# Group moments and spectral constants kept in SBUF between stages, eight x1 tiles handed over in SBUF, and a small copy moved from VectorE to ScalarE

## The chip, the core and the metric

The kernel runs on one core of one Trainium2 chip. The metric is the device time of one execution in microseconds; lower is better. Before the change three runs gave 4649.01, 4662.29 and 4662.36 us, so the median is 4662.29 us.

## The reference

Input `x` is 16 samples of 32 channels of 256 x 256 in f32. Two pre-activation layers follow each other:

```python
# layer 0: three 3x3 convolutions with weights mixed per sample from 4 experts
x = x + conv3(conv2(conv1(_gn(x))))      # mixing coefficients: softmax of a small MLP on the mean of _gn(x)
# layer 1: a spectral convolution on the middle 64 x 64 modes of a Hartley transform
x = x + L1_conv(_gn(x), weight, bias)
#   X = dht2d(x)[..., 96:160, 96:160]; even and odd parts times weight and flipped weight, summed over 32 channels
#   out = dht2d(zero-padded total, inverse) + bias
```

`_gn` is a group norm with 16 groups of 2 channels, and it needs the mean and variance of each group over the whole image. The result of layer 0 is called x1 here.

## The kernel before, in words

The program is four blocks that run one after the other. Each block has its own instruction streams for the five engines, and all engines meet at its end before the next block's first instruction.

1. **Convolutions** (`build_convs`): a software pipeline over 16 samples and 33 row blocks each. The x1 result goes to DRAM in tiles and its moments go to the tile `mv1` (mean and variance of each partition for each sample). After the loop the sync engine (SP), which issues nearly all DMAs, stores the last rows (`x<-out_D`, L284), then stores `mv1` to a DRAM scratch (L286), and then waits for all outstanding transfers.
2. **Forward transform** (`build_forward`): SP loads the spectral constants (`f_cst`, L922) and the moments (`f_mv`, L923), and then the first four x1 tiles (`f_xt`, L926, 1 MB each: 4 channels of one sample). TensorE, VectorE (DVE) and GpSimd turn the moments into scales (L970 to L1082). Then 16 samples x 8 groups of 4 channels run in a pipeline whose order is written out by hand. In the code `hi` (L1142) is ScalarE's (ACT) f16 high half of a tile, two instructions; `lo` (L1090) is DVE's low half, two instructions; `over_h` (L987 to L989) is TensorE's transform along one axis, into a pair of PSUM banks that groups of even or odd number use in turn; `take_y` copies its result to SBUF: one column per channel into `y_mid` (L1101) and the rest into `y` (L1103, two instructions); `over_w` (L998) is the transform along the other axis; `take_f` (L1153 to L1155) copies that out on ScalarE. `middle` (L1006) transforms `y_mid` once a sample. In step g ScalarE runs `hi` of group g+3 and then `take_f` of group g-1; DVE runs `lo` of group g+2 and then `take_y` of group g. SP loads a tile as soon as `lo` has read the tile four groups earlier in the same buffer; every second sample it also stores the modes, 2 x 4 DMAs of 256 KB (L937).
3. **Mixing** (`build_mix`): the modes times the spectral weight. The change does not touch it.
4. **Inverse** (`build_inverse`): the t2 tiles are zeroed (L1453, L1454), the mixed modes of the sample are spread into them, TensorE does the two transforms per channel (L1398, L1413), and DVE adds bias and x1 (L1468) into `i_ot`. SP loads four x1 tiles ahead of the loop (L1371). In the loop it stores a result tile (L1379) and loads the x1 tile four groups ahead (L1384) as soon as a group of 4 channels is done.

Of the kernel before, what the change touches and what calls it, by code (L numbers as in the profile page):

```python
# [22 lines left out]
P = 128  # L23
C = 32
IMG = 256
# [36 lines left out]
def build_convs(nc, x, w_c1, w_c2, w1, w2, w3, mode_w, turned_d, consts, x1d, stats1_d, S):  # L62
# [4 lines left out]
    with ExitStack() as ctx:  # L67
# [26 lines left out]
        taps = sb("taps", [P, 3, 3, 5, C])  # L94
# [14 lines left out]
        mv1 = sb("mv1", [P, S, 2])  # L109
# [17 lines left out]
        first = sb("first", [P, 8, 512 * 4])  # L127


        spare = first[:].rearrange("p a b -> p (a b)")  # L130
        w_rows = spare[:, 0:C * (M + 1)].rearrange("p (o x) -> p o x", o=C)
        w_cols = [spare[:, 2048 * (2 + i):2048 * (3 + i)].rearrange("p (x o) -> p x o", o=C) for i in range(2)]
# [26 lines left out]
            coeff_ready, stored_stats = (  # L159
                sem(n) for n in ("mean_ready", "gm_ready", "e_ready", "stq_ps", "stq_ready", "gap_ready", "hid_ps",  # L160
                                 "hid_ready", "log_ps", "lg_ready", "exp_ready", "coeff_ready", "stored_stats"))
# [9 lines left out]
        def _(sp):  # L171
# [5 lines left out]
            for i in range(4):  # L177
                sp.dma_start(first[:, 2 * i:2 * i + 2, :],
                             x[0].rearrange("c (r h) w -> (c r) (h w)", r=4)
                             [:, 4096 * i:4096 * (i + 1)].rearrange("p (a b) -> p a b", a=2)).then_inc(first_in[i], 16)  # L180
# [104 lines left out]
            sp.wait_ge(bn1_aggr, S)  # L285
            sp.dma_start(stats1_d, mv1[:]).then_inc(stored_stats, 16)  # L286
# [8 lines left out]
            sp.wait_ge(stored_stats, 16)  # L295
# [172 lines left out]
        def _(dve):  # L468
# [11 lines left out]
            link(nc.vector.memset(taps[:], 0.0))  # L480
# [23 lines left out]
            def first_stats(k):  # L504

                if k % 8 == 0:
                    dve.wait_ge(first_in[k // 8], 16)
                return nc.vector.bn_stats(bn0[:, k, :], first[:, k // 4, (k % 4) * 512:(k % 4 + 1) * 512])
# [353 lines left out]
def build_forward(nc, x1d, stats_d, spec, f_d, fm_d, turned_d, wt, S):  # L862
# [9 lines left out]
    with ExitStack() as ctx:  # L872
# [3 lines left out]
        cst = sb("cst", [P, NSPEC])  # L876
# [5 lines left out]
        mv = sb("mv", [P, S, 2])  # L882
# [13 lines left out]
        xt = [sb(f"xt{i}", [P, 4, 2 * IMG]) for i in range(NX)]  # L896
# [10 lines left out]
        here, pch, dch, pw, sp_ready, now_ready, prep, norm_ready, rs_ready = (  # L907
            sem(n) for n in ("here", "pch", "dch", "pw", "sp_ready", "now_ready", "prep", "norm_ready", "rs_ready"))
        x_here = [sem(f"x_here{i}") for i in range(NX)]

        hi_ready, lo_ready, y_ps, y_ready, f_ps, f_ready = (
            sem(n) for n in ("hi_ready", "lo_ready", "y_ps", "y_ready", "f_ps", "f_ready"))
# [7 lines left out]
        @block.sync  # L920
        def _(sp):
            sp.dma_start(cst[:], spec).then_inc(here, 16)  # L922
            sp.dma_start(mv[:], stats_d).then_inc(here, 16)  # L923

            def load(s, g):
                sp.dma_start(xt[g % NX][:], xv[s, :, 4 * g:4 * g + 4, :]).then_inc(x_here[g % NX], 16)  # L926
# [12 lines left out]


            def sample(s, n, q=None):
                for g in range(8):
                    sp.wait_ge(lo_ready, 2 * n + (2 * (8 + g - NX) + 2))
                    load(s, g)
                    if isinstance(s, int) and s == 1:
                        some_weights(g)
                    if g in (4, 7) and q is not None:
                        store(g // 7, q, n + (3, 7)[g // 7])

            def some_weights(g):  # L950
                load_weights(sp, turned_d, g // 4, g % 4, wt[g // 4], w_here)

            for k in range(1, NS):
                sample(k, (k - 1) * 8)
            with sp.Fori(0, S // NS - 1) as q:
                for k in range(NS):
                    sample(sp.snap(q * NS + (NS + k)), sp.snap(q * (NS * 8) + (NS + k - 1) * 8), None if k else q)
            store(0, S // NS - 1, (S - 1) * 8 + 3)
            store(1, S // NS - 1, (S - 1) * 8 + 7)
            for b in range(NX):  # L960
                sp.wait_ge(x_here[b], 16 * 2 * S)
            for half in range(2):
                sp.wait_ge(f_out[half], 64 * (S // NS) + 1)
            sp.wait_ge(mid_out, 16 * S + 1)
            sp.wait_ge(w_here, 2 * W_DMAS + 32)

        @block.tensor
        def _(pe):
            pe.wait_ge(here, 32)
# [7 lines left out]
            def over_h(g, n):  # L977

                buf, xb = g % 2, g % NX
                pe.wait_ge(lo_ready, n * 2 + 2)  # L980
                pe.wait_ge(y_ready, n + 1)
                for c in range(4):
                    for wc in range(2):
                        dst = b1[buf][:, wc, c * NH:(c + 1) * NH]
                        for a in range(2):
                            cols = slice(a * IMG + wc * P, a * IMG + (wc + 1) * P)
                            nc.tensor.matmul(dst, xh[xb][:, c, cols], wave[:, 0, a], start=(a == 0), stop=False)  # L987
                            nc.tensor.matmul(dst, xh[xb][:, c, cols], wave[:, 1, a], start=False, stop=False)
                            last = nc.tensor.matmul(dst, xl[xb][:, c, cols], wave[:, 0, a], start=False, stop=(a == 1))  # L989
                last.then_inc(y_ps, 1)  # L990
# [12 lines left out]
            def middle(s):  # L1003
                pe.wait_ge(mid_ready, s + 1)
                for wc in range(2):
                    last = nc.tensor.matmul(bs[0][0:C, 0:MW2], y_mid[:, wc, :], part_w(0, wc), start=(wc == 0), stop=(wc == 1))  # L1006
                last.then_inc(mid_ps, 1)
# [22 lines left out]
        def _(dve):  # L1030
# [10 lines left out]
            for counter in (f_ps, f_ready, y_ready):  # L1041
                dve.sem_inc(counter, 2)
# [3 lines left out]
            dve.wait_ge(here, 32)  # L1046
# [46 lines left out]
            def take_y(g, n, s):  # L1093
# [40 lines left out]
        def _(act):  # L1134
# [9 lines left out]

            def take_f(g, n, q, e):
# [11 lines left out]
            def sample(s, q, e, last):  # L1157
# [7 lines left out]
                for g in range(9):  # L1165
# [161 lines left out]
def build_inverse(nc, t_d, x1d, back, bias_bc, out_d, S):  # L1327
# [12 lines left out]
    with ExitStack() as ctx:  # L1340
# [8 lines left out]
        xt = [sb(f"xt{i}", [P, 4, 2 * IMG]) for i in range(NB)]  # L1349
# [14 lines left out]
        def _(sp):  # L1364
            def load_t(s):
                for h in range(2):
                    sp.dma_start(tt[h * M:(h + 1) * M], tv[s, :, 16 * h:16 * h + 16, :]).then_inc(t_here, 16)  # L1367
# [5 lines left out]
            def sample(s, n0, last):  # L1373
                for g in range(8):
                    if g == 1:
                        sp.wait_ge(t2_ready[1], 2 * S + 1 if last else sp.snap(s * 2 + 3))
                        load_t(0 if last else sp.snap(s + 1))
                    sp.wait_ge(o_ready, n0 + (4 * g + 4 + O_READY))  # L1378
                    sp.dma_start(ov[s, :, 4 * g:4 * g + 4, :], ot[g % NB][:]).then_inc(gone[g % NB], 16)  # L1379
                    if last and g >= 8 - NB:  # L1380
                        continue
                    at = s if g < 8 - NB else sp.snap(s + 1)
                    k = 4 * ((g + NB) % 8)
                    sp.dma_start(xt[g % NB][:], xv[at, :, k:k + 4, :]).then_inc(x_here[g % NB], 16)  # L1384
# [65 lines left out]
        def _(dve):  # L1450
# [8 lines left out]
            with dve.Fori(0, S) as s:  # L1459
                n0 = dve.snap(s * C)  # L1460
                for c in range(C):
# [6 lines left out]
                    nc.vector.scalar_tensor_tensor(ot[b][:, c % 4, :], ob[c % 4][:], bias_bc[:, c:c + 1], xt[b][:, c % 4, :],  # L1468
# [4 lines left out]
def build(nc, x, w_c1, w_c2, weight1, weight2, weight3, mode_w, bias, consts, spec, out):  # L1473
# [4 lines left out]
    x1_stats = scratch("x1_stats", [P, S, 2])  # L1478
# [3 lines left out]
    build_convs(nc, x, w_c1, w_c2, weight1, weight2, weight3, mode_w, turned, consts, x1, x1_stats, S)  # L1482
    with ExitStack() as ctx:

        sb = lambda name, shape: ctx.enter_context(nc.sbuf_tensor(name, shape, f32))
        back, bias_bc = sb("i_back", [P, 2 * IMG]), sb("i_bias_bc", [P, C])
        with ExitStack() as inner:

            wt = [inner.enter_context(nc.sbuf_tensor(f"m_wt{i}", [P, ROWS, M * C], f32)) for i in range(2)]
            build_forward(nc, x1, x1_stats, spec, modes, middle, turned, wt, S)  # L1490
            build_mix(nc, modes, middle, turned, mixed_modes, wt, back, bias_bc, spec, bias, S)
        build_inverse(nc, mixed_modes, x1, back, bias_bc, out, S)
# [20 lines left out]
```

## Time and profile before

| what | value |
|---|---|
| median of 3 runs | 4662.29 us |
| the profiled execution's own time | 4660.41 us |
| its span | 4658.6 us |
| convolutions | about 0 to 3309 us |
| forward transform, with its start | about 3309 to 3798 us |
| mixing | about 3798 to 3957 us |
| inverse | about 3957 to 4659 us |

The page gives busy time, waits and a chain for the whole span, but the four blocks have different limits, so each is read by itself: the table of stretches first, then the instructions in order of time where one block gives way to the next, then the waits of the block in question. The blocks' borders in the table are read from the timeline: the convolutions' last DVE work ends at about 3309 us, the first `hi` of the forward block starts at 3341 us, its last copy ends before 3798 us, and the first DMA of the inverse is issued at 3956 us.

### The profile page before, as it was taken

What the parts mean: (1) busy time and instruction counts of PE and PEld (TensorE: products, weight loads), DVE (VectorE), ACT (ScalarE), POOL (GpSimd) and SP (SyncE); (2) the same over time, 40 slices, a digit from 0 to 9 for tenths busy, and PEclk for the clock granted to TensorE, in tenths of its full rate; (3) what the DMA queues carried; (4) which work ended last, traced back from release to release, by engine and by line L of the source; (5) the groups of instructions that cost most, each with busy time, mean ns of one, the idle gap of its engine ahead of it and who ended that gap; (6) DMA issues with size and microseconds to landing.
All of it is one profiled execution on the core that took longest, in us unless ns stands there. A gap on an engine that the chain in (4) does not pass through costs nothing. (4 is left out here: it accounts for less than half of the span.)

```text
span 4658.6 us, 121027 instructions
## 1 busy us (share of the span) xinstructions
PE 4301.7 (92%) x40114; PEld 2663.6 (57%) x40114; DVE 2841.4 (61%) x4570; ACT 3286.9 (71%) x6225; POOL 1676.7 (36%) x1955
## 2 busy tenths in 40 slices
PE   4999999999999999999999999999677878999998
PEld 2544545454444544544444454545477777888887
DVE  4656556565655656555565655656589975555555
ACT  3877878787787878778787787878578876333333
POOL 4454554545455454554545455454300000000000
PEclk9999999999999999999999999999899989999999
DMA  5877777777777777777787777777799978999999
GB/s 143 194 180 173 191 189 179 175 193 176 183 183 190 179 177 189 178 180 193 171 196 176 175 190 185 181 177 193 235 365 346 340 273 355 388 406 403 402 401 377
DMA packets 676835, 1092.21 MB, mean 234 GB/s; under 512 B 117520, under 2 KB 548400, under 8 KB 616560
## 3 DMA queue, kind: packets, MB, share of 16 engines
q1 hardware_dynamic: 675952, 1090.82, 81.3%
q14 instruction: 92, 0.75, 0.1%
q8 instruction: 23, 0.38, 0.0%
q10 hardware_dynamic: 768, 0.26, 0.0%
HBM read 763.44 MB, written 327.43 MB: 234 GB/s over the span
## 5 line engine op out<-in xcount | busy, mean ns | idle before, releaser
L370 PE MATMUL bank<-ring_B,w_now 128*64 128x512 f16 (+1 forms) x14283 | 3097.3, 377 | 82.8 <-ACT ring_B L312 32.2
L370 PE MATMUL bank<-ring_A,w_now 128*64 128x512 f16 (+1 forms) x14283 | 3097.2, 377 | 0.0
L370 PEld LDWEIGHTS bank<-ring_B,w_now 128*64 128x64 f16 x14283 | 1537.1, 109 | 1560.8 <-ACT ring_B L310 68.7
L370 PEld LDWEIGHTS bank<-ring_A,w_now 128*64 128x64 f16 x14283 | 1537.4, 109 | 10.4
L308 ACT COPY ring_B<-ring_A 64x516 f32<-64x516 f32 x1590 | 988.2, 622 | 581.6 <-DVE ring_A L603 508.6
L603 DVE SCALAR_TENSOR_TENSOR ring_A<-bank,ring_A 128x512 f16<-128x512 f32 (+1 forms) x1027 | 696.2, 678 | 1103.3 <-ACT ring_A L438 1089.5
L310 ACT COPY ring_B<-ring_A 64x516 f32<-64x516 f32 x1059 | 658.5, 622 | 12.3
L438 ACT ACTIVATE ring_A<-bank 128x512 f16<-128x512 f32 (+1 forms) x1027 | 597.3, 582 | 31.9 <-PE bank L370 28.0
L761 POOL TENSOR_TENSOR ring_A<-xn,ring_A 128x512 f16<-128x512 f32 x515 | 582.5, 1131 | 94.6 <-POOL xn L759 91.7
L1468 DVE SCALAR_TENSOR_TENSOR i_ot<-i_ob,i_bias_bc,i_xt 128x512 f32<-128x512 f32 x512 | 361.1, 746 | 298.6 <-DMA i_xt<-x 221.0
L1413 PE MATMUL i_ob<-i_back,i_u 128*128 128x256 f32 x2048 | 529.6, 381 | 13.3 <-DVE i_ot L1468 12.0
L1439 ACT COPY i_u<-i_ub 128x256 f32<-128x256 f32 x512 | 190.5, 372 | 444.1 <-PE i_ub L1398 444.1
L1413 PEld LDWEIGHTS i_ob<-i_back,i_u 128*128 128x128 f32 x2048 | 386.8, 190 | 76.8 <-ACT i_u L1439 18.8
L758 POOL TENSOR_SCALAR ring_A<-x_in_B,norm_now 128x512 f16<-128x512 f32 x224 | 172.7, 771 | 696.0 <-DMA x_in_B<-in_x 490.5
L758 POOL TENSOR_SCALAR ring_A<-x_in_A,norm_now 128x512 f16<-128x512 f32 x240 | 185.1, 771 | 641.8 <-DMA x_in_A<-in_x 494.7
L1090 DVE SCALAR_TENSOR_TENSOR f_xl<-f_xt,f_scale_now,f_xh 128x1024 f16<-128x1024 f32 x256 | 316.4, 1277 | 46.5 <-ACT f_xh L1142 44.7
L1142 ACT ACTIVATE f_xh<-f_xt,f_scale_now 128x1024 f16<-128x1024 f32 x256 | 278.8, 1148 | 80.7 <-DMA f_xt<-x 43.6
L1398 PE MATMUL i_ub<-i_back,i_t 128*128 128x256 f32 x1026 | 306.4, 381 | 12.2 <-ACT i_t L1445 12.2
L998 PE MATMUL f_b<-f_cst,f_y 128*128 128x130 f32 x1024 | 156.0, 297 | 88.4 <-DVE f_y L1103 88.3
L987 PE MATMUL f_b<-f_wave,f_xh 128*128 128x65 f16 x2048 | 214.2, 199 | 7.4 <-issue 7.4
L311 ACT COPY ring_B<-ring_A 64x258 f32<-64x258 f32 x531 | 216.1, 407 | 6.2
L1398 PEld LDWEIGHTS i_ub<-i_back,i_t 128*128 128x128 f32 x1026 | 195.7, 191 | 39.0 <-ACT i_t L1445 12.4
(160 smaller groups left out, 4429.9 us busy)
## 6 DMA issues: line engine op xcount, KB each, us to landing
f_xt<-x SPq DMA_DIRECT2D x128, 1024.0 KB, 7.2
i_xt<-x SPq DMA_DIRECT2D x128, 1024.0 KB, 16.8
out<-i_ot SPq DMA_DIRECT2D x128, 1024.0 KB, 14.3
st_in_A<-in_x SPq DMA_DIRECT2D x65, 1024.0 KB, 7.5
st_in_B<-in_x SPq DMA_DIRECT2D x65, 1024.0 KB, 7.7
x_in_A<-in_x SPq DMA_DIRECT2D x324, 192.0 KB, 3.9
res_A<-in_x SPq DMA_DIRECT2D x324, 192.0 KB, 5.2
res_B<-in_x SPq DMA_DIRECT2D x324, 192.0 KB, 5.0
```

The lines of the kernel that those rows point to most:

```text
L308: engine(v(b, 1, s0, 2), v(a, 0, s0, 2))
L310: return engine(v(b, 0, s0, 2), v(a, 1, s0 - 1, 2))
L370: last = nc.tensor.matmul(dst[64 * half:64 * half + 64, 0:nb * IMG], w_now[n][:, w, 64 * dx:64 * dx + 64], r[side][:, kind, s0:s0 + nb, dx ...
L438: last = nc.scalar.activation(dst, src[:, b * IMG:(b + k) * IMG].rearrange("p (b w) -> p b w", b=k), ACT.Copy, scale=sc)
L603: last = nc.vector.scalar_tensor_tensor(at(1), src[:, b * IMG:(b + k) * IMG].rearrange("p (b w) -> p b w", b=k), sc, at(0), ALU.mult, ALU. ...
L758: nc.gpsimd.tensor_scalar(hi, src, norm_now[:, 0:1], norm_now[:, 1:2], ALU.mult, ALU.add).then_inc(hi_ready[0], 1)
L761: nc.gpsimd.tensor_tensor(lo, xn[:], hi, ALU.subtract).then_inc(lo_ready[0], 1)
L1090: nc.vector.scalar_tensor_tensor(part(xl[g % NX]), part(xt[g % NX]), scale_now[even][:, ch:ch + 1], part(xh[g % NX]), ALU.mult, ALU.subtra ...
L1142: nc.scalar.activation(part(xh[g % NX]), part(xt[g % NX]), ACT.Copy, scale=scale_now[even][:, ch:ch + 1]).then_inc(hi_ready, 1)
L1398: nc.tensor.matmul(ub[c % 2][:, 0:IMG], t2[c // 16][:, c % 16, :], back_h, start=True, stop=True).then_inc(u_ps, 1)
L1413: last = nc.tensor.matmul(ob[c % 4][:, a * IMG:(a + 1) * IMG], u[c % 2][:, a * P:(a + 1) * P], back_w, start=True, stop=True)
L1468: nc.vector.scalar_tensor_tensor(ot[b][:, c % 4, :], ob[c % 4][:], bias_bc[:, c:c + 1], xt[b][:, c % 4, :], ALU.add, ALU.add).then_inc(o_r ...
```

## The change

- `mv1` and the spectral constants are tiles that live through the later blocks. The store of the moments and both loads of the forward block's start (L286, L922, L923) go away. The constants are loaded once, by SP at the end of the convolutions' block, into a tile whose first use is the convolutions' `taps`.
- A 32 KB-per-partition tile `images` (four x1 tiles) is the x1 buffer of both the forward and the inverse block. SP loads the first four x1 tiles of sample 0 into it at the end of the convolutions' block, behind the stores of the last rows, and that block's end waits for them (`next_here`). In the forward block `x_here` is raised without a DMA.
- The inverse goes through the samples from the last to the first and through the channels from 16 on, so that its first four tiles are those that the forward block loaded last; its four leading loads (L1371) go away.
- `y_mid`'s copy is no longer DVE's. ScalarE does it, in a new function `take_mid`, after `hi` and `take_f` of its step, and it waits until DVE's copies of the same group are done. TensorE's `over_h` and `middle` get a wait for it (`mid_taken`).
- The 64 KB tile `first` of the convolutions becomes a 32 KB tile `low` and `images`.

```diff
-            sp.wait_ge(bn1_aggr, S)
-            sp.dma_start(stats1_d, mv1[:]).then_inc(stored_stats, 16)
+            sp.dma_start(spec_sb[:, 0:NSPEC], spec).then_inc(next_here, 16)
+            for g in range(4):
+                sp.dma_start(images[:, g], x1d[0, :, 4 * g:4 * g + 4].rearrange("p c a w -> p (c a w)")).then_inc(next_here, 16)
...
-            sp.wait_ge(stored_stats, 16)
+            sp.wait_ge(next_here, 80)
...
-            sp.dma_start(cst[:], spec).then_inc(here, 16)
-            sp.dma_start(mv[:], stats_d).then_inc(here, 16)
...
             for g in range(NX):
-                load(0, g)
+                sp.sem_inc(x_here[g], 16)
...
                 pe.wait_ge(y_ready, n + 1)
+                pe.wait_ge(mid_taken, n + 1)
...
                 dve.wait_ge(f_ps, n + 1)
-                if g == 0:
-                    dve.wait_ge(mid_ps, s + 1)
                 made = b1[buf][:, :, 0:4 * NH].rearrange("p x (c k) -> p x c k", c=4)
-                nc.vector.tensor_copy(y_mid[:, :, 4 * g:4 * g + 4], made[:, :, :, NH - 1])
...
+            def take_mid(g, n, s):
+                act.wait_ge(y_ready, n + 3)
+                if g == 0:
+                    act.wait_ge(mid_ps, s + 1)
+                made = b1[g % 2][:, :, 0:4 * NH].rearrange("p x (c k) -> p x c k", c=4)
+                nc.scalar.copy(y_mid[:, :, 4 * g:4 * g + 4], made[:, :, :, NH - 1]).then_inc(mid_taken, 1)
...
                     if g:
                         take_f(g - 1, n0 + (g - 1), q, e)
+                    if g < 8:
+                        take_mid(g, n0 + g, s)
...
-            load_t(0)
+            load_t(sample_of(0))
             for g in range(NB):
-                sp.dma_start(xt[g][:], xv[0, :, 4 * g:4 * g + 4, :]).then_inc(x_here[g], 16)
+                sp.sem_inc(x_here[g], 16)
```

On SP, at the end of the convolutions and the start of the forward block, before the change (`x` is the x1 scratch, `cst` the constants):

```order
L284 DMA x<-out_D 32x2x256
L229 REGISTER_ALU
L229 COMPARE_AND_BRANCH
L286 DMA x_stats<-mv 128x32
L67 UNCONDITIONAL_BRANCH
L920 UNCONDITIONAL_BRANCH
L922 DMA f_cst<-spec 128x1322
L923 DMA f_mv<-x_stats 128x32
L926 DMA f_xt<-x 128x2048 x9
```

The same place after the change (`spectral` holds the constants):

```order
L284 DMA x<-out_D 32x2x256
L229 REGISTER_ALU
L229 COMPARE_AND_BRANCH
L286 DMA spectral<-spec 128x1322
L288 DMA images<-x 128x2048 x4
L67 UNCONDITIONAL_BRANCH
L920 UNCONDITIONAL_BRANCH
L923 DMA images<-x 128x2048 x5
```

The load of the constants and the first four of the nine x1 loads have moved from behind the border between the blocks (the two branches) to ahead of it.

On ScalarE, in the forward block's loop, step 2 before the change:

```order
L1138 REGISTER_ALU [waits f_x_here1]
L1142 ACTIVATE f_xh<-f_xt,f_scale_now 128x1024 [waits f_y_ps]
L1142 ACTIVATE f_xh<-f_xt,f_scale_now 128x1024
L1153 ACTIVATE f_fs<-f_b,f_rs_now 128x2x64 [waits f_f_ps]
L1154 ACTIVATE f_fs<-f_b,f_rs_now 128x64
L1155 ACTIVATE f_fs<-f_b,f_rs_now 128x64
```

The same step after the change:

```order
L1133 REGISTER_ALU [waits f_x_here1]
L1137 ACTIVATE f_xh<-images,f_scale_now 128x1024 [waits f_y_ps]
L1137 ACTIVATE f_xh<-images,f_scale_now 128x1024
L1157 ACTIVATE f_fs<-f_b,f_rs_now 128x2x64 [waits f_f_ps]
L1158 ACTIVATE f_fs<-f_b,f_rs_now 128x64
L1159 ACTIVATE f_fs<-f_b,f_rs_now 128x64
L1147 COPY f_y_mid<-f_b 128x2x4 [waits f_y_ready]
```

Each step of ScalarE has one more instruction, the copy into `f_y_mid`, and it waits for DVE before the next step's `hi` can start.

## Rows read from the trace of the kernel before

**Rows 1.** Stretches: engines' busy time (x instructions), TensorE clock, DMA share, GB/s
```profile
40.00:3309.00 3269.00, 3123.80 (x28736) 1605.91 (x28736) 1924.16 (x3148) 2580.63 (x4854) 1661.79 (x1934) 1.00 0.75 180
...
3341.00:3798.00 457.00, 364.07 (x7232) 344.00 (x7232) 405.72 (x655) 368.04 (x688) 0.00 (x0) 0.94 0.94 338
...
4159.00:4659.00 500.00, 476.75 (x2179) 410.34 (x2177) 272.14 (x413) 160.83 (x411) 0.00 (x0) 1.00 1.02 397
```
**Rows 2.** Timeline at the border to the forward block: start, us, engine, line
```profile
3311.88 1.79 SPq L286 DMA_DIRECT2D x_stats<-mv  x1
...
3319.95 0.17 DVE L1044 MEMSET f_ones<- 128x128 f32 x1 [10.16 <-PEq L67]
...
3322.99 0.23 DVE L1048 CAST f_wave<-f_cst 128x130 f16<-128x130 f32 x1 [2.85 <-DMA f_mv<-x_stats]
...
3340.88 4.27 ACT L1142 ACTIVATE f_xh<-f_xt,f_scale_now 128x1024 f16<-128x1024 f32 x4 [32.07 <-DVE f_scale_now L1082]
```
**Rows 3.** DMA issues, 3300 to 3345 us: KB each, median us to landing
```profile
f_cst<-spec SPq DMA_DIRECT2D x1, 661.0 KB, 3.5
...
x_stats<-mv SPq DMA_DIRECT2D x1, 16.0 KB, 6.6
```
**Rows 4.** Stretches at the border, columns as in rows 1
```profile
3314.00:3317.00 3.00, 0.00 (x0) 0.00 (x0) 0.00 (x0) 0.00 (x0) 0.00 (x0) 0.50 0.94 324
3317.00:3319.00 2.00, 0.00 (x0) 0.00 (x0) 0.00 (x0) 0.00 (x0) 0.00 (x0) 0.50 0.15 47
3319.00:3334.00 15.00, 1.42 (x5) 1.20 (x6) 3.93 (x17) 0.00 (x0) 5.83 (x2) 0.50 0.87 322
...
3328.00:3331.00 3.00, 0.00 (x0) 0.00 (x0) 0.00 (x0) 0.00 (x0) 3.00 (x2) 0.50 1.02 429
```
**Rows 5.** Timeline of DVE, forward block
```profile
3560.06 2.48 DVE L1090 SCALAR_TENSOR_TENSOR f_xl<-f_xt,f_scale_now,f_xh 128x1024 f16<-128x1024 f32 x2
3562.46 0.16 DVE L1101 COPY f_y_mid<-f_b 128x8 f32<-128x8 f32 x1
3562.53 0.74 DVE L1103 COPY f_y<-f_b 128x256 f32<-128x256 f32 x2
3563.20 2.47 DVE L1090 SCALAR_TENSOR_TENSOR f_xl<-f_xt,f_scale_now,f_xh 128x1024 f16<-128x1024 f32 x2
```
**Rows 6.** Timeline of ACT, forward block
```profile
3562.32 0.36 ACT L1153 ACTIVATE f_fs<-f_b,f_rs_now 128x128 f32<-128x128 f32 x1
...
3562.96 2.19 ACT L1142 ACTIVATE f_xh<-f_xt,f_scale_now 128x1024 f16<-128x1024 f32 x2
...
3565.69 2.21 ACT L1142 ACTIVATE f_xh<-f_xt,f_scale_now 128x1024 f16<-128x1024 f32 x2
...
3582.11 0.19 ACT L1159 COPY f_rs_mid<-f_gm 128x1 f32 x1 [0.94 <-ACT f_f_mid L1174]
3582.22 0.20 ACT L1160 COPY f_rs_now<-f_rsq 128x16 f32 x1
...
3582.62 4.27 ACT L1142 ACTIVATE f_xh<-f_xt,f_scale_now 128x1024 f16<-128x1024 f32 x4 [0.20 <-ACT f_rs_now L1160]
```
**Rows 7.** Waits in the forward block: us in total, times, longest us
```profile
DVE f_xl L1090 <- ACT f_xh L1142: 44.7, 29, 3.0
ACT f_xh L1142 <- DMA f_xt<-x: 43.6, 29, 3.6
```
**Rows 8.** Groups of instructions, DVE, 3340 to 3800 us
```profile
L1101 DVE COPY f_y_mid<-f_b 128x8 f32<-128x8 f32 x128 | 20.1, 157 | 2.4 <-PE f_b L989 2.0 <-PE f_bs L1006 0.4
```
**Rows 9.** Timeline at the start of the inverse
```profile
3959.87 1.76 DVE L1454 MEMSET i_t<- 128x2048 f32 x1 [0.38 <-issue]
...
3966.64 0.75 DVE L1468 SCALAR_TENSOR_TENSOR i_ot<-i_ob,i_bias_bc,i_xt 128x512 f32<-128x512 f32 x1 [3.55 <-PE i_ob L1413]
...
3972.34 0.41 SPq L1379 DMA_DIRECT2D out<-i_ot  x1
```
**Rows 10.** Waits, 4159 to 4659 us, columns as in rows 7
```profile
DVE i_ot L1468 <- DMA i_xt<-x: 206.0, 85, 4.4
```

More of the change, by code:

```diff
@@ L92, in build_convs @@
         stage = sb("stage", [P, 3, C * TAPS])
-        taps = sb("taps", [P, 3, 3, 5, C])
+        taps = spec_sb.rearrange("p (n x y c) -> p n x y c", n=3, x=3, y=5)
         sumsq = sb("sumsq", [P, 3])
@@ L126, in build_convs @@
         coeff = sb("coeff", [P, E, C])
-        first = sb("first", [P, 8, 512 * 4])
-        spare = first[:].rearrange("p a b -> p (a b)")
+        low = sb("low", [P, 4, 512 * 4])
+        first = lambda k: (low, images)[k // 4][:, k % 4]
+        spare = low[:].rearrange("p a b -> p (a b)")
         w_rows = spare[:, 0:C * (M + 1)].rearrange("p (o x) -> p o x", o=C)
-        w_cols = [spare[:, 2048 * (2 + i):2048 * (3 + i)].rearrange("p (x o) -> p x o", o=C) for i in range(2)]
+        w_cols = [spare[:, 2048 * (2 + i) - 1024:2048 * (3 + i) - 1024].rearrange("p (x o) -> p x o", o=C) for i in range(2)]
         bank = [[ps(f"bank{n}{i}", [P, 512]) for i in range(2)] for n in range(3)]
@@ L177, in _ @@
             for i in range(4):
-                sp.dma_start(first[:, 2 * i:2 * i + 2, :],
+                sp.dma_start((low, images)[i // 2][:, 2 * (i % 2):2 * (i % 2) + 2, :],
                              x[0].rearrange("c (r h) w -> (c r) (h w)", r=4)
@@ L479, in _ @@
             dve.wait_ge(res_zeroed, 1)
-            link(nc.vector.memset(taps[:], 0.0))
+            link(nc.vector.memset(spec_sb, 0.0))
             dve.wait_ge(loaded, 6 * 16)
@@ L895, in build_forward @@
         rs_mid = sb("rs_mid", [P, 1])
-        xt = [sb(f"xt{i}", [P, 4, 2 * IMG]) for i in range(NX)]
+        xt = [images[:, i].rearrange("p (c w) -> p c w", c=4) for i in range(NX)]
         xh = [sb(f"xh{i}", [P, 4, 2 * IMG], f16) for i in range(NX)]
@@ L1004, in middle @@
                 pe.wait_ge(mid_ready, s + 1)
+                pe.wait_ge(mid_taken, s * 8 + 10)
                 for wc in range(2):
@@ L1040, in _ @@
                 dve.sem_inc(counter, 1)
-            for counter in (f_ps, f_ready, y_ready):
+            for counter in (f_ps, f_ready, y_ready, mid_taken):
                 dve.sem_inc(counter, 2)
@@ L1324, in _, with build_inverse @@
             last.then_inc(masks, 1)
-def build_inverse(nc, t_d, x1d, back, bias_bc, out_d, S):
+def build_inverse(nc, t_d, x1d, back, bias_bc, images, out_d, S):
     f32 = mybir.dt.float32
@@ L1348, in build_inverse @@
         u = [sb(f"u{i}", [P, IMG]) for i in range(2)]
-        xt = [sb(f"xt{i}", [P, 4, 2 * IMG]) for i in range(NB)]
+        xt = [images[:, i].rearrange("p (c w) -> p c w", c=4) for i in range(NB)]
+        channel = lambda c: (c + C // 2) % C
+        sample_of = lambda s: S - 1 - s if isinstance(s, int) else s * -1 + (S - 1)
         ot = [sb(f"ot{i}", [P, 4, 2 * IMG]) for i in range(NB)]
@@ L1489, in build @@
             wt = [inner.enter_context(nc.sbuf_tensor(f"m_wt{i}", [P, ROWS, M * C], f32)) for i in range(2)]
-            build_forward(nc, x1, x1_stats, spec, modes, middle, turned, wt, S)
+            build_forward(nc, x1, mv1, cst, images, modes, middle, turned, wt, S)
             build_mix(nc, modes, middle, turned, mixed_modes, wt, back, bias_bc, spec, bias, S)
-        build_inverse(nc, mixed_modes, x1, back, bias_bc, out, S)
+        build_inverse(nc, mixed_modes, x1, back, bias_bc, images, out, S)
 _INS = ["x", "L0_conv_w_c1", "L0_conv_w_c2", "L0_conv_weight1", "L0_conv_weight2", "L0_conv_weight3",
```

47 lines of the change are left out of this document (23 added, 24 removed).

## The prediction

> **What bounds the kernel now.** I read the stretches first, because the four blocks have different limits. In the convolutions TensorE is busy 3123.8 of 3269 us [rows 1]; the edits there rename tiles and touch nothing inside the loop, so I leave them at nothing: SP issues the same four loads of the first sample, and the tile for the taps is as large as before. In the forward block no engine is full by this view: DVE 405.7 of 457 us, ScalarE 368.0, transfers at 338 GB/s. In the inverse TensorE is busy 476.8 of 500 us, while 206.0 us of DVE waits there end on an x1 load [rows 1, 10].
>
> Then the borders, in order of time. At the end of the convolutions SP issues the store of the moments at 3311.88 us, which lands 6.6 us later, at 3318.5; DVE's first work of the forward block is at 3319.95 [rows 2, 3]. DVE then waits 2.85 us for the moments to come back, and a chain of small work ends in ScalarE's first `hi` at 3340.88. The four x1 loads run beside that chain: traffic stops about 3334, nearly 7 us before a tile is wanted [rows 2, 4].
>
> Last, the pace of the forward block. DVE's step (one group) takes 3.14 us, from 3560.06 to 3563.20, in stretches without a wait [rows 5]. ScalarE's takes 2.73 us, from 3562.96 to 3565.69 [rows 6]. So DVE paces, and 29 of 128 steps stall besides, 44.7 us in all [rows 7].
>
> **The change part by part.**
>
> *Border to the forward block.* What goes is the moments' round trip: DVE's 2.85 us wait. What comes is that the border waits for the constants and four x1 tiles. That is 4 x 1024 KB and 661 KB, 4.87 MB [rows 3]; a tile is 128 x 2048 in f32. They queue on SP behind the last stores, where the moments' store stood, so they are issued from 3311.9 on. The pipe is still full then: 324 GB/s in 3314 to 3317, and empty only after that, 47 GB/s [rows 4]. From 3317 the same bytes need 15.1 us at the 322 GB/s that the loads had before, and 11.4 us at the best stretch, 429 GB/s [rows 4]; I take the middle rate, 375 GB/s, 13.0 us, so the last tile lands at 3330.0 in place of the moments' 3318.5. The chain of small work begins 11.5 us later, and loses its 2.85 us wait: +8.7 us. Nothing hides this. Before, the loads lay beside the chain; now the chain stands behind them. Bounds: the loads start at once at 3311.9 and run at 429 GB/s, ending at 3323.3: +2.0. Or they take 15 us from 3318.5 on: +12.2. Below +2.0 it can't come, since the bytes don't fit into less time at any rate of these rows.
>
> A rule that speaks further against the edit: the Trainium skill ("DMA: Bandwidth & Descriptors", Specifications) gives an HBM limit of about 358 GB/s for a core, under a fabric ceiling of 435. By it the loads would need 13.6 us, and the border would cost +9.3. The trace shows 429 GB/s in one stretch and 397 over 500 us of the inverse [rows 1, 4], so the limit doesn't hold here as stated.
>
> *The small copy, DVE's side.* The copy lasts 157 ns, 128 times, 20.1 us in all [rows 8]. But it overlaps its neighbours: it starts at 3562.46, while the `lo` before it ends at 3562.54, and the next copy starts at 3562.53 [rows 5]. What leaves a step is some 0.075 us, which is 9.6 us over 128 steps; the 20.1 is the upper bound.
>
> *ScalarE's side.* It gets one more copy a step. No row shows ScalarE reading 8 columns from PSUM. The nearest from below are two tiny copies from SBUF, 0.11 us from start to start; from above it is the 0.36 us copy of 128 columns from PSUM plus the 0.20 us by which a `hi` follows a wait for another instruction, 0.56 [rows 6]. I take 0.2, near the tiny ones, since 0.19 and 0.20 are the durations of copies of 1 and 16 columns. Then a step of ScalarE is 2.93 us, still under DVE's new 3.06.
>
> *The new wait.* The copy waits for DVE's copies of the same group, and behind it in ScalarE's queue stands the `hi` of the group four ahead. So that `hi` starts some 0.3 us after DVE has finished group g, and its first half (1.15 us) is done at about 1.4 us. DVE wants it after one more step, at 3.06, so 1.6 us remain. TensorE waits too, as `over_h` of group g+2 needs the bank that the copy reads. But ahead of it stands `over_w` of group g, and the copy is done beside that. At nothing, both; if ScalarE is late, the first rival prices it.
>
> *What is given back.* Of the 29 stalls, one a sample (15) is the chain of ScalarE at the sample's end, from the last `y` through the store of `f_mid` to the next `hi` [rows 6]. It starts at DVE's copy of `y`, so a step that is shorter in its shadow gains nothing: 15 x 0.075 = 1.1 us. The other 14 are tiles that land late. Each load is released by `lo` four steps earlier, so shorter steps cut 0.3 us from its slack, and the stall grows by that: 14 x 0.3 = 4.2 us. The forward block gains 9.6 - 1.1 - 4.2 = 4.3 us.
>
> *The inverse.* Four loads (4.19 MB) disappear, in a block whose later part waits for loads. But they are the leading ones. The block's start is held by the clearing of the t2 tiles, which ends at 3961.6; DVE's first add at 3966.64 was waiting for TensorE, not for a tile; and the loop's first transfer goes out at 3972.34, when group 0 is done [rows 9]. From there on the issues are the same, in the same number, behind the same conditions. So nothing is gained by what happened before it. Upper bound: the four loads at 397 GB/s [rows 1], 10.6 us. Reversed samples and rotated channels move the same tiles of 1 MB; SP gets a register instruction more in a few places, while it waits for DVE or its queue anyway.
>
> *Sum.* The profiled execution took 4660.4 us (1.9 below the median): 4660.4 + 8.7 - 4.3 + 0 = 4664.8 us, say 4665.
>
> **The rivals.**
>
> *ScalarE becomes the pace of the forward block* (slower). Place: the new copy between two `hi`. It decides from 0.33 us on (3.06 - 2.73). At the upper bound, 0.56, the step is 3.29 in place of 3.14: +0.15 over 113 steps, +17 us, and with the border 4660.4 + 8.7 + 17 = 4686. For it: the copy waits for another engine, and ScalarE, which could work ahead of DVE, is tied to it, so after a late tile it no longer catches up. Against it: the tiny copies of rows 6.
>
> *DVE gets the whole copy back* (faster): 20.1 us in place of 9.6, and no stall grows, since the tiles that were late were late for another reason: 4660.4 + 8.7 - 20.1 = 4649. Against it: the starts in rows 5.
>
> *The inverse gets its four loads back*: it waits for transfers over most of its length, and fewer bytes end earlier: 4664.8 - 10.6 = 4654. For it: 206 us of waits for loads [rows 10]. Against it: the loop starts from the same state.
>
> **How the numbers follow.** Chances: forecast 0.56 (its own range 4656 to 4673, by the border's bounds and a forward gain of 0 to 9.6), ScalarE's pace 0.18, the whole copy 0.12, the inverse 0.14. A measurement of this kernel can tell about 0.3% from no change, 14 us: 4648.3 to 4676.3 around the median. Slower is most of the first rival, 0.16, and a tail of the forecast, 0.02. Faster needs the whole copy with an early border, or that and the inverse together: 0.10. The same: 0.72. The range reaches from just below the whole copy's 4649 to most of the way to ScalarE's 4686: 4647 to 4682.
>
> **What would show it.** The gap of DVE before its first work in the forward block grows from 10.16 us to some 21.7, and the first `hi` starts some 8.7 us later, without a wait for the moments. The step of DVE, from pair of `lo` to pair of `lo`, falls to about 3.06 us. The small copy on ScalarE takes about 0.2 us, and its waits name DVE. The first add of the inverse stands as far behind the block's start as before. I am wrong if the first `hi` comes earlier than 3341, if ScalarE's step is above 3.06 us, or if the inverse is shorter by several us.

## The result, and the profile after

The changed kernel took 4667.57 us (median of 20 executions), the kernel before 4651.05 us (20 executions): ratio 1.0032, 95% interval 1.0025 to 1.0040, or 15 us more (12 to 19; the two medians themselves are 16.5 apart). The forecast was 4665 us, as 4.6 us on top of an execution of 4660.4. Time and direction came out near, the size of the loss did not: it is three times as large. At 0.32% it also stands just outside the 0.3% that the prediction called no change.

The border between the convolutions and the forward block, as a timeline of the changed kernel (start, us, engine, line, operation, in brackets the idle time before it); it answers to [rows 2]:

```profile
3313.06 0.17 DVE L698 COPY x_mv<-mv_now 128x2 f32 x1
...
3314.88 1.75 SPq L286 DMA_DIRECT2D spectral<-spec  x1
3316.67 4.33 SPq L288 DMA_DIRECT2D images<-x  x4
...
3335.67 0.17 DVE L1043 MEMSET f_ones<- 128x128 f32 x1 [22.44 <-issue]
...
3335.89 0.23 DVE L1046 CAST f_wave<-spectral 128x130 f16<-128x130 f32 x1
...
3353.77 6.35 ACT L1137 ACTIVATE f_xh<-images,f_scale_now 128x1024 f16<-128x1024 f32 x6 [41.53 <-DVE f_scale_now L1080]
```

DVE's gap before its first work grew from 10.16 to 22.44 us, and the cast that waited 2.85 us for the moments has no wait any more. From the convolutions' last copy (3313.06) to the first `hi` (3353.77) it is 40.7 us; before it was 31.3, from this copy to the `hi` at 3340.88 [rows 2]:

```profile
3309.62 0.17 DVE L696 COPY mv<-mv_now 128x2 f32 x1
```

The loads fill that gap, as the stretches show (span, five engines, TensorE clock, DMA share, GB/s; they answer to [rows 4]):

```profile
3314.00:3317.00 3.00, 0.00 (x0) 0.00 (x0) 0.00 (x0) 0.00 (x0) 0.00 (x0) 0.50 0.99 412
3317.00:3319.00 2.00, 0.00 (x0) 0.00 (x0) 0.00 (x0) 0.00 (x0) 0.00 (x0) 0.50 1.08 416
3319.00:3334.00 15.00, 0.00 (x0) 0.00 (x0) 0.00 (x0) 0.00 (x0) 0.00 (x0) 0.50 0.85 349
3334.00:3345.00 11.00, 1.19 (x4) 1.00 (x4) 2.37 (x14) 0.00 (x0) 5.82 (x2) 0.50 0.00 0
```

The 349 GB/s of the third stretch are a mean that includes its last 3 us, in which little moves. In slices of 1 us from 3305 to 3345 the traffic is above 400 in most slices from 3313 to 3331, and gone by 3334:

```profile
GB/s 207 245 203 248 210 251 230 393 442 418 418 402 459 373 312 372 421 429 425 434 410 451 418 426 426 434 188 66 25 0 0 0 0 0 0 0 0 0 0 0
```

Before, the same bytes ran while TensorE, DVE and GpSimd worked on the scales. Now every engine reads 0.00 while they run, and the work on the scales begins when no byte moves. The stretches at 412 and 416 GB/s are also above the 358 GB/s that the Trainium skill ("DMA: Bandwidth & Descriptors", Specifications) gives as a core's HBM limit. The same page of the Trainium skill (under Measured) gives about 358 for a core when both cores of a pair stream, and 425 for a single core's load of 16 MB. This kernel runs on one core, and its 412 and 416 are near the second figure.

In the forward block DVE has a step of 3.06 us where it had 3.14 [rows 5], from 3786.76 to 3789.82 in this timeline, and the small copy stands among ScalarE's work:

```profile
3784.66 2.19 ACT L1137 ACTIVATE f_xh<-images,f_scale_now 128x1024 f16<-128x1024 f32 x2
...
3786.76 2.47 DVE L1088 SCALAR_TENSOR_TENSOR f_xl<-images,f_scale_now,f_xh 128x1024 f16<-128x1024 f32 x2
...
3787.39 0.17 ACT L1147 COPY f_y_mid<-f_b 128x8 f32<-128x8 f32 x1
3787.44 2.21 ACT L1137 ACTIVATE f_xh<-images,f_scale_now 128x1024 f16<-128x1024 f32 x2
...
3789.82 2.47 DVE L1088 SCALAR_TENSOR_TENSOR f_xl<-images,f_scale_now,f_xh 128x1024 f16<-128x1024 f32 x2
```

The copy lasts 0.17 us, but the next `hi` starts 0.05 us after it does. ScalarE's step is 2.78 us (3784.66 to 3787.44), 0.05 more than before [rows 6]. The waits of the forward block, 3354 to 3803 us (us in total, times, longest), answer to [rows 7]:

```profile
DVE f_xl L1088 <- ACT f_xh L1137: 48.6, 29, 2.6
PE f_b L985 <- ACT f_y_mid L1147: 43.3, 35, 2.5
...
ACT f_xh L1137 <- DMA images<-x: 36.5, 25, 3.3
...
PE f_b L996 <- DVE f_y L1098: 39.6, 87, 0.7
```

DVE waits for `hi` as often as before, 3.9 us longer in all. TensorE's waits for the small copy are new. In the same view of the kernel before (3341 to 3798 us) there was only its wait for DVE's `y`:

```profile
PE f_b L998 <- DVE f_y L1103: 88.3, 95, 3.6
```

The two together are now 82.9 us, so for the most part one name took the place of another.

The inverse starts as before: in its timeline DVE's first add stands 6.70 us behind the start of the clearing of the second t2 tile (6.77 before [rows 9]), and it waits for TensorE, not for a tile.

```profile
3964.60 1.76 DVE L1467 MEMSET i_t<- 128x2048 f32 x1 [0.38 <-issue]
...
3971.30 0.75 DVE L1481 SCALAR_TENSOR_TENSOR i_ot<-i_ob,i_bias_bc,images 128x512 f32<-128x512 f32 x1 [3.50 <-PE i_ob L1426]
```

That four loads are gone is seen in the page, where 763.44 MB were read before:

```profile
HBM read 759.23 MB, written 327.42 MB: 233 GB/s over the span
```

### The profile page after: what moved, and what is told of

Same layout as the page of the kernel before. It is cut to its first block and busy times, and to the rows that moved or that the text cites. A ratio compares the mean times of both kernels' runs of the same rounds, so it can differ in the third digit from the quotient of the medians.

```text
span 4661.1 us, 121070 instructions
## 1 busy us (share of the span) xinstructions
PE 4294.7 (92%) x40114; PEld 2649.8 (57%) x40114; DVE 2833.8 (61%) x4442; ACT 3298.6 (71%) x6353; POOL 1677.0 (36%) x1955
## 5 line engine op out<-in xcount | busy, mean ns | idle before, releaser
L1481 DVE SCALAR_TENSOR_TENSOR i_ot<-i_ob,i_bias_bc,images 128x512 f32<-128x512 f32 x512 | 360.9, 746 | 296.6 <-DMA images<-x 191.9
L1426 PEld LDWEIGHTS i_ob<-i_back,i_u 128*128 128x128 f32 x2048 | 387.1, 190 | 74.3 <-ACT i_u L1452 15.5
L1088 DVE SCALAR_TENSOR_TENSOR f_xl<-images,f_scale_now,f_xh 128x1024 f16<-128x1024 f32 x256 | 316.4, 1277 | 50.5 <-ACT f_xh L1137 48.6
L1137 ACT ACTIVATE f_xh<-images,f_scale_now 128x1024 f16<-128x1024 f32 x256 | 280.1, 1148 | 83.8 <-DVE f_scale_now L1080 41.5
L985 PEld LDWEIGHTS f_b<-f_wave,f_xh 128*128 128x128 f16 x2048 | 193.4, 98 | 63.8 <-issue 38.6
L1411 PEld LDWEIGHTS i_ub<-i_back,i_t 128*128 128x128 f32 x1026 | 195.5, 191 | 39.0 <-ACT i_t L1458 12.4
```

Of the source, the lines that this page charges most:

```text
L1088: nc.vector.scalar_tensor_tensor(part(xl[g % NX]), part(xt[g % NX]), scale_now[even][:, ch:ch + 1], part(xh[g % NX]), ALU.mult, ALU.subtra ...
L1411: nc.tensor.matmul(ub[c % 2][:, 0:IMG], t2[c // 16][:, c % 16, :], back_h, start=True, stop=True).then_inc(u_ps, 1)
L1426: last = nc.tensor.matmul(ob[c % 4][:, a * IMG:(a + 1) * IMG], u[c % 2][:, a * P:(a + 1) * P], back_w, start=True, stop=True)
```

## The experiments

Times are ratios to the kernel before on the same chip, with 95% intervals; 0.001 is 4.65 us. The table has the marks of each profiled execution in us: when DVE makes the last copy of the convolutions, from there to the first `hi` (border), from the first `hi` to the last `y` (forward), and from the inverse's first add to the end.

| kernel | convolutions end | border | forward | inverse | ratio (interval) |
|---|---|---|---|---|---|
| before | 3309.6 | 31.3 | 454.1 | 692.0 | 1 |
| before, again (two traces) | 3305.7, 3309.6 | 31.7, 31.9 | 450.7, 453.3 | 687.8, 685.2 | one execution each |
| after | 3313.1 | 40.7 | 448.3 | 689.8 | 1.0032 (1.0025 to 1.0040) |
| after, again | 3303.2 | 40.9 | 447.3 | 683.8 | 1.0034 (1.0021 to 1.0047) |
| border part alone | 3312.5 | 40.6 | 449.0 | 689.7 | 1.0037 (1.0024 to 1.0050) |
| small copy alone | 3310.6 | 31.2 | 443.6 | 686.3 | 0.9994 (0.9982 to 1.0006) |
| reversed inverse alone | 3305.7 | 31.3 | 450.3 | 688.1 | 1.0003 (0.9994 to 1.0012) |
| before, new tile places | 3313.3 | 32.2 | 450.9 | 688.4 | 0.9998 (0.9988 to 1.0007) |
| after, copy back on DVE | 3313.8 | 40.8 | 452.7 | 694.8 | 1.0023 (1.0012 to 1.0035) |
| after, inverse loads its own | 3314.5 | 40.9 | 454.7 | 697.0 | 1.0022 (1.0013 to 1.0031) |
| after, x1 loaded in forward | 3316.7 | 30.7 | 450.2 | 695.1 | 1.0013 (1.0004 to 1.0022) |
| after, loads in mid convolutions | 3319.7 | 28.3 | 447.8 | 685.5 | 1.0006 (0.9996 to 1.0016) |
| after, loads spread | 3304.1 | 28.4 | 452.3 | 690.4 | 0.9994 (0.9984 to 1.0004) |

The first traces of before and after have spans of 4658.6 and 4661.1 us, 2.5 us apart, where the times are 15 apart. So the differences of blocks between two traces can't be added up to the loss.

**The loads away from the border, all five at once.** SP issues them between samples 7 and 8 of the convolutions:

```diff
             for half in range(2):
+                if half:
+                    for k, n in (("C", 1), ("A", 5), ("B", 5), ("D", 1)):
+                        sp.wait_ge(stored[k], 64 * n + 1)
+                    sp.dma_start(spec_sb[:, 0:NSPEC], spec).then_inc(next_here, 16)
+                    for g in range(4):
+                        sp.dma_start(images[:, g], x1d[0, :, 4 * g:4 * g + 4].rearrange("p c a w -> p (c a w)")).then_inc(next_here, 16)
...
-            sp.dma_start(spec_sb[:, 0:NSPEC], spec).then_inc(next_here, 16)
-            for g in range(4):
-                sp.dma_start(images[:, g], x1d[0, :, 4 * g:4 * g + 4].rearrange("p c a w -> p (c a w)")).then_inc(next_here, 16)
```

> The changed kernel, with the load of the constants and of the four x1 tiles issued halfway through the convolutions (between sample 7 and 8) in place of at their end, so that nothing is transferred at the border. Theory A (the border's exposed transfer is the loss): the first hi comes some 28 us after the convolutions' last DVE work, in place of 40.5 in the changed kernel and 31.1 before; the time falls by 12 to 13 us against the changed kernel, to at most 5 us over before. Rival B (the loss sits in the forward block, in ScalarE's tie to DVE, or in the new tiles' places): the time falls by less than 5 us. Either way the convolutions may lose 0 to 5 us to the 4.9 MB in their middle.

The border fell to 28.3 us, 12.4 less than after, and most of the loss went. Part of it came back where the loads now run, which the stretches of four samples show (columns as above):

```profile
1501.20:1701.50 200.30, 194.00 (x1796) 99.29 (x1792) 119.65 (x196) 160.60 (x302) 102.18 (x120) 1.00 0.77 183
1701.50:1908.20 206.70, 195.62 (x1796) 100.18 (x1792) 120.05 (x196) 160.59 (x302) 102.21 (x120) 0.99 0.81 201
1908.20:2111.10 202.90, 195.96 (x1796) 100.67 (x1792) 119.64 (x195) 160.59 (x302) 102.47 (x120) 0.99 0.75 181
2111.10:2311.70 200.60, 194.10 (x1796) 99.93 (x1794) 119.77 (x195) 160.57 (x302) 102.33 (x120) 1.00 0.76 183
```

The sample that carries the loads took 206.7 us, 6.4 more than the one before it, with the same work on all engines. Of these, 1.6 us are busy time of TensorE at a granted clock of 0.99, which the next sample has too, without the loads, at 202.9 us. The other 4.8 us are idle time of TensorE, and the waits (1701.5 to 1908.2 us; us in total, times, longest) say why:

```profile
POOL ring_A L762 <- DMA x_in_A<-in_x: 37.9, 4, 12.0
ACT ring_B L312 <- DVE ring_A L607: 37.4, 42, 6.0
POOL ring_A L762 <- DMA x_in_B<-in_x: 36.4, 4, 10.5
...
PEld bank L374 <- ACT ring_B L316: 7.1, 5, 5.2
```

GpSimd waited 74.3 us for the convolutions' own inputs, against 53.2 in the sample before, though its waits for ScalarE fell by 14 us beside that. The delay went on through DVE and ScalarE to TensorE: the longest waits of these two steps are 6.0 and 5.2 us, and were 1.6 and 0.5 in the sample before. By these waits, 4.87 MB at once stood in the way of the inputs.

**The small copy back on DVE**, in the changed kernel:

```diff
-                pe.wait_ge(mid_taken, n + 1)
...
+                if g == 0:
+                    dve.wait_ge(mid_ps, s + 1)
                 made = b1[buf][:, :, 0:4 * NH].rearrange("p x (c k) -> p x c k", c=4)
+                nc.vector.tensor_copy(y_mid[:, :, 4 * g:4 * g + 4], made[:, :, :, NH - 1])
...
-                        take_mid(g, n0 + g, s)
```

> The changed kernel with y_mid's copy back on DVE, as before, and TensorE's waits for it gone. Theory A: the forward block, from first hi to last y, goes back from 449 to about 454 us (step 3.14 in place of 3.06 us), so the time rises by 3 to 6 us against the changed kernel. Rival B (the copy on ScalarE costs more than it saves, since TensorE waits for it 43 us): the time falls by 3 us or more.

Its ratio is 1.0023 (1.0012 to 1.0035) against 1.0032 (1.0025 to 1.0040) of the changed kernel. The intervals overlap, and the expected rise of 3 to 6 us isn't seen. Most of the loss stays with the copy on DVE, so ScalarE is not its cause; a few microseconds either way this run alone can't tell.

**The inverse loads its own first tiles again**, in the changed kernel:

```diff
             for g in range(NB):
-                sp.sem_inc(x_here[g], 16)
+                sp.dma_start(xt[g], xv[S - 1, :, channel(4 * g):channel(4 * g) + 4, :]).then_inc(x_here[g], 16)
```

> The changed kernel in which the inverse again loads its four leading tiles itself, into the same tiles, with the reversed order kept. Theory A: these loads lie beside the clearing of t2 and the first group: no change, within 2 us. Rival C (the inverse is bound by its transfers, so the four loads saved were worth 10 us): the time rises by 8 to 11 us against the changed kernel.

4.19 MB more are loaded and the time does not rise (1.0022 against 1.0032). The four saved loads are worth nothing that can be measured.

**The x1 tiles loaded in the forward block**, the constants still at the convolutions' end:

```diff
-            for g in range(4):
-                sp.dma_start(images[:, g], x1d[0, :, 4 * g:4 * g + 4].rearrange("p c a w -> p (c a w)")).then_inc(next_here, 16)
...
-            sp.wait_ge(next_here, 80)
+            sp.wait_ge(next_here, 16)
...
-                sp.sem_inc(x_here[g], 16)
+                load(0, g)
```

> The changed kernel with the four x1 tiles loaded at the start of the forward block, as before; the moments stay in SBUF, and the constants are still loaded at the end of the convolutions. Theory A: the border waits for the last stores and 0.66 MB only, the chain of small work starts without a wait, and the first hi comes 28 to 30 us after the convolutions' last DVE work, 10 to 12 us less than in the changed kernel, 1 to 3 less than before; the time falls by 10 to 12 us. Rival B: it falls by less than 5 us.

The border is 30.7 us, ten less than after: the four tiles are what fills it. DVE's gap is 2 us longer than before, with only the constants left to load there, and the wait for the moments is gone:

```profile
3316.75 0.17 DVE L696 COPY x_mv<-mv_now 128x2 f32 x1
...
3329.25 0.17 DVE L1041 MEMSET f_ones<- 128x128 f32 x1 [12.33 <-issue]
...
3347.41 6.34 ACT L1135 ACTIVATE f_xh<-images,f_scale_now 128x1024 f16<-128x1024 f32 x6 [31.48 <-DVE f_scale_now L1078]
```

The time, 1.0013, is some 9 us below the changed kernel's (10 to 12 were expected) and yet above before, though no longer border stands behind it. That, and a convolution end at 3316.7, raised the question whether the border is all of the loss.

**The kernel before, twice more**, unaltered, one execution each.

> The kernel before, once more, for a second trace of it. Theory D (a sample of the convolutions takes 201 to 202 us in every version, by chance more or less): the convolutions end within 3309 to 3318 us, as in the five traces of changed versions (3313 to 3320), and the inverse takes 685 to 697 us. Theory E (the changed versions' convolutions are slower by their tiles' places): they end at 3306 to 3311, as in the first trace.

> The kernel before, a third trace; expected as for the second.

Their spans were 4647.0 and 4652.6 us against 4658.6 in the first trace, and the differences lie in all blocks. The first trace was a long execution. Of the two ends of the convolutions, 3305.7 us lies in neither of the expected ranges and 3309.6 in both, so these traces decide nothing between the two theories.

**The kernel before with only the new tile places**: `taps`, the first sample's tile and the moments stand where the change puts them, nothing else.

```diff
-        taps = sb("taps", [P, 3, 3, 5, C])
+        taps = spec_sb.rearrange("p (n x y c) -> p n x y c", n=3, x=3, y=5)
...
-        first = sb("first", [P, 8, 512 * 4])
+        low = sb("low", [P, 4, 512 * 4])
+        first = lambda k: (low, images)[k // 4][:, k % 4]
```

> The kernel before with nothing changed but the convolutions' tiles: first split into low and images, taps in the tile spectral, the moments ahead of the block's other tiles; all DMAs, waits and copies as before. Theory D: no change, within 3 us. Theory E: 4 to 8 us slower, all of it in the convolutions.

0.9998, with an upper end of 3 us more: the places don't cost the 4 to 8 us of theory E, although this one trace has a late end of the convolutions (3313.3). A mark of one trace was no evidence for a cost here.

**The loads spread**: constants and first tile behind sample 7, a tile each behind samples 9, 11 and 13.

```diff
-            for half in range(2):
-                with sp.Fori(half * S // 2, (half + 1) * S // 2) as s:
+            for half, start, end in ((0, 0, 8), (1, 8, 10), (1, 10, 12), (1, 12, 14), (1, 14, 16)):
...
+                    sp.dma_start(spec_sb[:, 0:NSPEC], spec).then_inc(next_here, 16)
+                if half:
+                    g = (start - 8) // 2
+                    sp.dma_start(images[:, g], x1d[0, :, 4 * g:4 * g + 4].rearrange("p c a w -> p (c a w)")).then_inc(next_here, 16)
+                with sp.Fori(start, end) as s:
```

> The changed kernel with the constants and one x1 tile loaded after sample 7, and one more tile after each of samples 9, 11 and 13, in place of all at the end. Theory A and D: the first hi comes 28 us after the convolutions' end, as with all loads after sample 7, no sample of the convolutions is stretched (there one took 206.7 us), and the time is 5 to 10 us under the kernel before. Theory E: it is within 4 us of the kernel before.

The timeline of its border:

```profile
3304.10 0.17 DVE L701 COPY x_mv<-mv_now 128x2 f32 x1
...
3314.22 0.17 DVE L1046 MEMSET f_ones<- 128x128 f32 x1 [9.95 <-issue]
3314.44 0.23 DVE L1049 CAST f_wave<-spectral 128x130 f16<-128x130 f32 x1
...
3332.51 6.34 ACT L1140 ACTIVATE f_xh<-images,f_scale_now 128x1024 f16<-128x1024 f32 x6 [29.23 <-DVE f_scale_now L1083]
```

The gap is back at 9.95 us and the cast doesn't wait, so the border is 28.4 us, the moments' 2.85 us wait shorter than before. No sample is stretched: the longest takes 201.5 us. At 0.9994 the whole loss is gone: the time is clearly below the changed kernel's and not to be told from the kernel before's. The 5 to 10 us under before that theories A and D asked for are not shown; it is 3 us less, from 7 less to 2 more.

**Each part alone, on the kernel before.** First the border part, with the tile places that it needs:

```diff
-            sp.wait_ge(bn1_aggr, S)
-            sp.dma_start(stats1_d, mv1[:]).then_inc(stored_stats, 16)
+            sp.dma_start(spec_sb[:, 0:NSPEC], spec).then_inc(next_here, 16)
+            for g in range(4):
+                sp.dma_start(images[:, g], x1d[0, :, 4 * g:4 * g + 4].rearrange("p c a w -> p (c a w)")).then_inc(next_here, 16)
```

> Only the border's part of the change: moments and constants kept in SBUF, constants and four x1 tiles loaded at the end of the convolutions; y_mid's copy on DVE and the inverse with its own leading loads and its old order, as before. Theory A: 8 to 10 us slower than before, all of it between the convolutions' end and the first hi (41 us in place of 31.8). Theory F (the reversed inverse costs some 4 us of the changed kernel's 15): the same 8 to 10 here, since the inverse is the old one.

It carries the whole loss by itself, 1.0037, which is 17 us and more than the 8 to 10 expected, and DVE's gap is that of the changed kernel:

```profile
3312.48 0.17 DVE L698 COPY x_mv<-mv_now 128x2 f32 x1
...
3335.03 0.17 DVE L1041 MEMSET f_ones<- 128x128 f32 x1 [22.38 <-issue]
```

Then the small copy:

```diff
+                pe.wait_ge(mid_taken, n + 1)
...
-                nc.vector.tensor_copy(y_mid[:, :, 4 * g:4 * g + 4], made[:, :, :, NH - 1])
...
+                    if g < 8:
+                        take_mid(g, n0 + g, s)
```

> The kernel before with only y_mid's copy moved to ScalarE, with its waits. Theory A: 1 to 6 us faster, in the forward block (step of DVE 3.06 in place of 3.14 us, part of it given back in waits). Rival B (the tie to DVE costs more than the copy): 2 us or more slower, with longer stalls of DVE on hi.

DVE's step is 3.06 us (3559.33 to 3562.39 in this timeline), as in the changed kernel, and the time 0.9994, from 8 us less to 3 us more.

```profile
3559.33 2.48 DVE L1092 SCALAR_TENSOR_TENSOR f_xl<-f_xt,f_scale_now,f_xh 128x1024 f16<-128x1024 f32 x2
3561.72 0.75 DVE L1102 COPY f_y<-f_b 128x256 f32<-128x256 f32 x2
3562.39 2.47 DVE L1092 SCALAR_TENSOR_TENSOR f_xl<-f_xt,f_scale_now,f_xh 128x1024 f16<-128x1024 f32 x2
```

Last, the inverse's reversed order:

```diff
+        channel = lambda c: (c + C // 2) % C
+        sample_of = lambda s: S - 1 - s if isinstance(s, int) else s * -1 + (S - 1)
...
-                sp.dma_start(xt[g][:], xv[0, :, 4 * g:4 * g + 4, :]).then_inc(x_here[g], 16)
+                sp.dma_start(xt[g], xv[S - 1, :, channel(4 * g):channel(4 * g) + 4, :]).then_inc(x_here[g], 16)
```

> The kernel before with only the inverse's order changed: samples from the last to the first, channels from 16 on, with its own four leading loads into its own tiles. Theory A: no change, within 2 us. Theory F: 3 to 6 us slower, in the inverse, after its start.

1.0003, from 3 us less to 6 more: no cost of the order is seen. Theory F's 3 to 6 us are not excluded by this run alone, but the border part, which has the old order, carries the loss without it.

**The changed kernel again**, unaltered.

> The changed kernel once more, unaltered. Open is where some 5 to 8 us of its loss are, beside the 9 us at the border to the forward block. Theory A (the convolutions are really slower in it): they end at 3312 to 3317 us in this trace again, as in the five traces so far that have all the loads or the constants at their end, and the time is 13 to 17 us above before. Theory B (the convolutions' end moves by chance from execution to execution, by the number of samples that take 202.5 us in place of 200 to 201.5): it may lie anywhere from 3304 to 3317 us, and where it lies below 3309 us, the span stays within 12 us of before. Both expect the border at 40 to 41 us.

The time repeats, 1.0034, and so does the border, 40.9 us. The convolutions' end does not: 3303.2 us, ten earlier than in the first trace of the same program. That the convolutions always end late in it is refuted. But this traced execution is the shortest of seven, 4647.1 us where their median is 4662.6, so it doesn't show where a typical execution loses its time. Two samples of this trace, as stretches:

```profile
1494.20:1694.30 200.10, 193.99 (x1796) 100.04 (x1794) 119.50 (x195) 160.53 (x302) 102.35 (x120) 1.00 0.77 184
1694.30:1897.20 202.90, 196.05 (x1796) 101.03 (x1794) 119.51 (x196) 160.54 (x302) 102.57 (x120) 0.99 0.75 181
```

and two of the changed kernel's first trace:

```profile
1299.30:1499.20 199.90, 193.92 (x1796) 99.48 (x1792) 119.21 (x195) 160.53 (x302) 102.28 (x120) 1.00 0.77 184
1499.20:1701.90 202.70, 195.86 (x1796) 100.41 (x1794) 119.78 (x196) 160.53 (x302) 102.28 (x120) 0.99 0.76 181
```

A sample with a granted clock of 0.99 has 1.9 to 2.1 us more of TensorE's busy time for the same matmuls, and these two samples are 2.8 us longer than the neighbours shown. Against the mean of all the other samples of their traces they and their like are 2.4 us (this trace) and 1.6 us (the first) longer. The first trace has four such samples (202.4 to 202.7 us), this one has one.

## Why the prediction was right or wrong

**The border: mechanism and size right.** The forecast was a gap of about 21.7 us and a first `hi` 8.7 us later; measured were 22.44 us and 9.4 us (40.7 less 31.3). The five traces with the four tiles at the convolutions' end give 40.6 to 40.9 us, so this term hardly scatters. That the loads are the cause was shown by moving them: borders of 28.3 to 30.7 us. The moments' wait was rightly taken off, too; it is the 3 us by which the spread version's border is shorter than before. The rate in the working was 375 GB/s from the moment the pipe is free. The trace has some 413 GB/s from 3314 to 3331 and then a tail of three slices that carries 0.28 MB in all; a rate that was higher than assumed and a tail that the working didn't have nearly cancel.

**The forward block: the step right, the gain not measurable.** DVE's step came out at 3.06 us, so the copy gave back 0.075 us a step and not its whole 157 ns. That refutes the rival of 20.1 us, under which the step would be 2.98 us. In this pair of traces the block is 5.8 us shorter, which is 9.6 us less the 3.9 us by which the waits for `hi` grew; the forecast was 4.3. The stalls did not grow where the working put them, though: ScalarE's waits for tiles fell, from 43.6 to 36.5 us, so it is luck that the 3.9 come near the working's 4.2. And in time the copy alone gives 2.8 us less, with an interval that holds no gain as well as the forecast 4.3. Traces of one kernel differ as much: 450.7 to 454.1 us in three of before.

**ScalarE's pace: refuted.** The copy adds 0.05 us to its step, less than the 0.2 that I took and far from the 0.33 at which it would decide. Putting the copy back does not lower the time by what that rival asks, 17 us. That the copy is done beside `over_w` did not hold in 35 of the 128 steps, where `over_h` waits for it; but these waits stand in the place of others that TensorE had, and the time of the small copy alone shows no loss, so "at nothing" held.

**The inverse: right.** The first add stands where it stood, the saved bytes are worth nothing that can be measured, and no effect of the new order is seen.

**What failed: the sum's base, and with it the size.** The step that makes the sum against the profiled execution's own time used 4660.4 us, "1.9 below the median" of three. Twenty executions have a median of 4651.05, so the base was 9 us too high. The forecast change of +4.6 was some 10 us too small against the +15 measured. The two errors cancel in the predicted time; its being near the measured one is to that extent luck. From the right base the same sum, with its +4.4, gives 4655.5, 12 below the result. One bound is also not what its working says: the lower end of the forecast's own range, 4656, should by 4660.4 + 2.0 - 9.6 be 4653.

Of those 10 us up to 4.3 are the forward gain, which the time doesn't show. The rest has no place in the sum. The three parts run alone, 17 us more, 3 less and 1 more, add up to the 15 of the whole, so no interplay of the parts is needed, and as far as is known the rest comes with the border part. That part alone measures 17 us (11 to 23) where its trace shows 9.3; the changed kernel measures 15 (12 to 19) with 9.4. By the lower ends of these intervals some 2 us of the loss stand outside the border. Not every run asks for that: the two other variants with the same border, 1.0023 and 1.0022, are 10 to 11 us above before (6 to 16), which the border nearly fills. The version with the x1 tiles loaded in the forward block does ask for it: its border is no longer than before, and its time 6 us more (2 to 10). The convolutions looked like that place at first; the second trace of the changed kernel showed that they need not end late, and the tile places alone showed no cost. Where these microseconds lie stays open. What is shown is that with the loads spread, and all else as in the changed kernel, the whole loss is gone.

## What to carry to other kernels

A load that is taken ahead of a border where all engines meet becomes part of the border, unless it is issued early enough to land beside other work: 4.87 MB behind the last stores cost 9 us, the same bytes spread over six samples of the block before showed no cost, and issued all at once there they stretched one sample by 4 to 6. Bytes saved at the head of a block that waits for something else first can gain nothing, as here 4.19 MB. And where executions of one program lie 15 us apart, take the base of the sum from many executions, and ask more than one trace before a few microseconds of a long stretch are given a cause.

## What the runs showed of the hardware

Two profiled executions of one unaltered program had spans of 4661.1 and 4645.3 us. A part of that is visible: single convolution samples in which the granted clock reads 0.99, nearly all of it at the 2.4 GHz level, in place of 1.00. They are 1.6 to 2.4 us longer than the others' mean, and their number differs, four of fifteen in one trace of the changed kernel, one in the other. What makes the clock fall in a sample was not found. On ScalarE a copy of 8 columns from PSUM that lasts 0.17 us delays what follows by only 0.05 us; on DVE the copy that left, 157 ns long, had cost its step 0.075 us.
